# Output projection of an attention block from plain fp32 operands instead of split fp32r pairs

### What does this kernel compute?

```python
mod = (_silu(c) @ wmod).reshape(c.shape[0], 6, 1, -1)
sa, ca, ga, sb, cb, gb = (mod[:, i] for i in range(6))   # ga, gb then clamped away from 0
h = _layernorm(x) * (1 + ca) + sa
x = x + ga * attn(h)
h = _layernorm(x) * (1 + cb) + sb
x = x + gb * ffn(h)          # shared expert + 16 experts, top 4 of a softmax router

def attn(x):
    q, k, v = x @ Wq, x @ Wk, x @ Wv          # 16, 4 and 4 heads of 128; q and k get rope
    probs = softmax(q @ k.T / sqrt(128) + causal)
    out = probs @ v                           # (batch, seq, 16 * 128)
    return out @ Wo                           # (2048, 256)
```

### What does the change do?

The tile `oT` becomes one plain fp32 copy and `wo` plain fp32 weights that DMAs write straight in. The residual subtraction of `oT` and the splits of Wo's pieces go, and `project_out` issues four plain fp32 matmuls a unit instead of 12 fp32r ones. The tile `spare` grows so that what follows in memory keeps its place. The split pieces ahead of the shared expert's are six instead of ten.

```diff
-SPLITS = 10
+SPLITS = 6
...
-            wo = at(scope, "wo", [P, 2, HEADS, HID], F32R)
+            wo = at(scope, "wo", [P, HEADS, HID], F32)
...
-            oT = at(scope, "oT", [P, 2, 2, SEQ], F32R)
-            spare = at(scope, "spare", [P, 1024], F32)
+            oT = at(scope, "oT", [P, 2, SEQ], F32)
+            spare = at(scope, "spare", [P, 1024 + 4096 + 512], F32)
...
-        splits = [piece_of(wk, wk_v, all_k), q4[0], q4[1], piece_of(wv, wv_v, all_k), q4[2], o4[0], q4[3], o4[1], o4[2], o4[3]]
+        splits = [piece_of(wk, wk_v, all_k), q4[0], q4[1], piece_of(wv, wv_v, all_k), q4[2], q4[3]]
...
-        BY_POOL = tuple([1, 5, 9] + list(range(SHARED_AT, EXPERTS_AT)) + [EXPERTS_AT + 1, EXPERTS_AT + 2])
+        BY_POOL = tuple([1] + list(range(SHARED_AT, EXPERTS_AT)) + [EXPERTS_AT + 1, EXPERTS_AT + 2])
...
+            for r in range(4):
+                sp.dma_start(wo[:, 4 * r:4 * r + 4, :], wo_v[:, 4 * r:4 * r + 4, :]).then_inc(in_wo[r], 16)
             sp.wait_ge(blank_ok, 2)
...
-                    pe.wait_ge(o_lo, u)
+                    pe.wait_ge(o_hi, u)
...
-                pe.wait_ge(o_lo, u + 1)
+                pe.wait_ge(o_hi, u + 1)
...
-                    wait_split(pe, O_SPLIT[p // 2])
+                    pe.wait_ge(in_wo[p // 2], 16)
                 for j in range(2):
                     for t in range(NT):
-                        for n, (os, ws) in enumerate(PASSES):
-                            mm = nc.tensor.matmul(y_ps[:, t, :], oT[:, os, j, t * P:(t + 1) * P], wo[:, ws, 2 * p + j, :],
-                                                  start=(p == 0 and j == 0 and t == 0 and n == 0),
-                                                  stop=(p == UNITS - 1 and j == 1 and n == 2), skip_group_check=True)
+                        mm = nc.tensor.matmul(y_ps[:, t, :], oT[:, j, t * P:(t + 1) * P], wo[:, 2 * p + j, :],
+                                              start=(p == 0 and j == 0 and t == 0), stop=(p == UNITS - 1 and j == 1), skip_group_check=True)
...
-                nc.scalar.activation(oT[:, 0], o_ps[:, :, :], ACT.Copy).then_inc(o_hi, 1)
+                nc.scalar.activation(oT[:, :, :], o_ps[:, :, :], ACT.Copy).then_inc(o_hi, 1)
...
-            def o_rest(b, p):
-                u = UNITS * b + p
-                dve.wait_ge(o_hi, u + 1)
-                nc.vector.tensor_tensor(oT[:, 1], o_ps[:, :, :], oT[:, 0].bitcast(F32), ALU.subtract).then_inc(o_lo, 1)
...
-                    if p > 0:
-                        o_rest(b, p - 1)
-                    elif not first:
-                        o_rest(b - 1, UNITS - 1)
```

More of the change, by code:

```diff
@@ L220, in build @@
         raw_in = [sem(f"raw_in{i}") for i in range(RAW)]
+        in_wo = [sem(f"in_wo{i}") for i in range(4)]
         c_step, mod_cols, cols_out, gates_step, diag_ok, mod_rows, rows_out = (sem(n) for n in (
@@ L232, in build @@
         s_ok, max_ok, exp_ok, rsum_ok, norm_ok = (sem(n) for n in ("s_ok", "max_ok", "exp_ok", "rsum_ok", "norm_ok"))
-        pT_ok, pT_hi, pT_lo, o_ok, o_hi, o_lo = (sem(n) for n in ("pT_ok", "pT_hi", "pT_lo", "o_ok", "o_hi", "o_lo"))
+        pT_ok, pT_hi, pT_lo, o_ok, o_hi = (sem(n) for n in ("pT_ok", "pT_hi", "pT_lo", "o_ok", "o_hi"))
         d_ok, y_read, x1_ok = (sem(n) for n in ("d_ok", "y_read", "x1_ok"))
@@ L265, in build @@
         all_k = slice(0, KV * HD)
-        o4 = [(wo_v[:, 4 * r:4 * r + 4, :], wo[:, :, 4 * r:4 * r + 4, :], 4) for r in range(4)]
-        splits = [piece_of(wk, wk_v, all_k), q4[0], q4[1], piece_of(wv, wv_v, all_k), q4[2], o4[0], q4[3], o4[1], o4[2], o4[3]]
+        splits = [piece_of(wk, wk_v, all_k), q4[0], q4[1], piece_of(wv, wv_v, all_k), q4[2], q4[3]]
         K_SPLIT, V_SPLIT = 0, 3
-        Q_SPLIT = [1, 2, 4, 6]
-        O_SPLIT = [5, 7, 8, 9]
+        Q_SPLIT = [1, 2, 4, 5]
         SHARED_AT = SPLITS
@@ L1016, in batch @@
                     if first and p == 1:
-                        split_hi(6)
-                    if first and p in (0, 1, 3, 4):
-                        split_hi({0: 5, 1: 7, 3: 8, 4: 9}[p])
+                        split_hi(5)
                     if last and p in (4, 5):
@@ L1529, in batch @@
                         q_times_cos(ab, ap)
-                    if first and p < 4:
-                        split_lo((4, 6, 7, 8)[p])
+                    if first and p < 2:
+                        split_lo((4, 5)[p])
                     if first and p == 0:
@@ L1561, in _ @@
             act_rest(0)
-            o_rest(b, UNITS - 1)
             product(1)
@@ L1744, in batch @@
                         add_x(b - 1)
-                    if first and p == 5:
-                        split_lo(9)
                     if first and p in (1, 3, 5, 6):
@@ L1765, in batch @@
                         split_lo(SHARED_AT + p - 4)
-                    if first and p == 0:
-                        split_lo(5)
             for b in range(BATCH):
```

### What did one profiled run look like?

The page is one execution under the profiler, slowest core; times in us unless marked ns, Lnnn a source line. Parts: engine busy times, 40 slices in busy tenths (PEclk is TensorE's granted clock), DMA queues, the critical chain, the costliest instruction groups (busy, mean ns, idle before and its releaser), DMA issues.

```text
span 503.6 us, 9870 instructions
## 1 busy us (share of the span) xinstructions
PE 418.0 (83%) x2923; PEld 380.3 (76%) x2923; DVE 380.7 (76%) x983; ACT 282.0 (56%) x781; POOL 314.9 (63%) x262
## 2 busy tenths in 40 slices
PE   3696798999997998998999889996688999999800
PEld 3686687899887887987889767785577899999700
DVE  4968888878988789988888886475888866666426
ACT  3535766676675464756567643662658756555400
POOL 2656577858566469865599943739035577777723
PEclk9979999999999899999999999998889999999955
DMA  8711159999940000100001131313669788778574
GB/s 262 273 43 43 43 186 346 338 339 340 333 150 2 0 24 24 46 1 3 1 34 36 56 86 55 111 44 104 211 198 240 141 131 134 131 131 130 69 212 143
DMA packets 55451, 65.35 MB, mean 130 GB/s; under 512 B 3560, under 2 KB 48744, under 8 KB 55400
## 3 DMA queue, kind: packets, MB, share of 16 engines
q1 hardware_dynamic: 47096, 54.04, 35.0%
q0 software_dynamic: 8304, 10.69, 13.1%
HBM read 29.09 MB, written 35.62 MB: 129 GB/s over the span
## 4 chain that ended last, share of the span: by engine, by line
PE 35%; DVE 26%; issue 13%; ACT 11%; POOL 9%; DMA 4%; SPq 1%; DVEq 0%; ACTq 0%; POOLq 0%
PE bank L637 9%; PE bank L661 6%; POOL x_rows L1704 3%; PE bank L457 3%; PE bank L540 3%; PE bank L649 2%; DVE oT L1235 2%; DVE nmax L1215 2%; ACT work L922 2%; POOL work L1683 2%; DVE work L1182 2%; ACT work L902 2%; PE bank L604 2%; PE bank L623 2%; DVE pT L1229 1%
## 5 line engine op out<-in xcount | busy, mean ns | idle before, releaser
L1718 POOL DMA_INDIRECT sums<-out_of,ids x47 | 73.2, 1557 | 35.1 <-ACT out_of L1070 27.2
L1683 POOL TENSOR_TENSOR work<-work,rsum 128x768 f32<-128x768 f32 x32 | 47.1, 1472 | 71.5 <-DVE rsum L1223 71.4
L540 PE MATMUL bank<-wo,oT 128*128 128x256 f32 x384 | 53.8, 291 | 13.6 <-DVE oT L1235 13.5
L637 PE MATMUL bank<-w_all,xT 128*128 x282 | 58.0, 342 | 5.7 <-DVE xT L1422 5.1
L540 PEld LDWEIGHTS bank<-wo,oT 128*128 128x128 f32 x384 | 49.4, 195 | 16.2 <-DVE oT L1235 15.9
L457 PE MATMUL bank<-hT,wq 128*128 128x256 f32 x384 | 55.2, 296 | 0.2 <-DVE work L1182 0.2
L457 PEld LDWEIGHTS bank<-hT,wq 128*128 128x128 f32 x384 | 50.5, 199 | 1.3 <-issue 1.0
L637 PEld LDWEIGHTS bank<-w_all,xT 128*128 128x128 f32 x282 | 45.3, 193 | 8.1 <-issue 8.0
L661 PE MATMUL bank<-w_all,aT 88*128 x282 | 45.2, 296 | 0.0
L1665 POOL TENSOR_TENSOR work<-work,sinT 128x512 f32<-128x512 f32 x32 | 44.5, 1392 | 0.3 <-ACT work L902 0.3
L1668 POOL TENSOR_TENSOR work<-work 128x512 f32<-128x512 f32 x32 | 42.3, 1323 | 3.7 <-DVE work L1182 1.3
(11 more groups left out here) (206 smaller groups left out, 1110.5 us busy)
## 6 DMA issues: line engine op xcount, KB each, us to landing
x_rows<-blank SPq DMA_DIRECT2D x4, 4968.0 KB, 36.8
x_of_tile<-x_rows SPq DMA_DIRECT2D x47, 138.0 KB
raw<-gate_up_dram SPq DMA_DIRECT2D x10, 512.0 KB
sums<-blank SPq DMA_DIRECT2D x3, 1152.0 KB, 9.6
summed<-sums SPq DMA_DIRECT2D x12, 256.0 KB, 4.9
raw<-down_dram SPq DMA_DIRECT2D x8, 352.0 KB
raw<-wq_dram SPq DMA_DIRECT2D x4, 512.0 KB
raw<-wo_dram SPq DMA_DIRECT2D x4, 512.0 KB
```

The lines of the kernel that those rows point to most:

```text
L540: mm = nc.tensor.matmul(y_ps[:, t, :], oT[:, os, j, t * P:(t + 1) * P], wo[:, ws, 2 * p + j, :], start=(p == 0 and j == 0 and t == 0 and n ...
L637: mm = nc.tensor.matmul(gu_ps[t % 2], xT[:, t % 2, xsel, kc, :], w_gu[:, e, ws, kc, :, :].rearrange("p e g n -> p (e g) n"), start=(k == 0 ...
L1683: nc.gpsimd.tensor_tensor(e, e, by, ALU.mult).then_inc(norm_ok, 1)
L1718: nc.gpsimd.indirect_dma_start(sums_d[t % SUMS][:, :], bass.IndirectOffsetOnAxis(ids[:, t % IDS:t % IDS + 1], 0), out_of[:, t % 4, :], Non ...
```

### How long did it take before?

| | |
|---|---|
| median of 3 runs | 508.44 us (507.94 to 509.6) |
| profiled execution, time / span | 505.37 / 503.6 us |
| busy: PE (TensorE) / DVE (VectorE) | 418.0 (83%) / 380.7 us (76%) |
| busy: POOL (GpSimd) / ACT (ScalarE) | 314.9 (63%) / 282.0 us (56%) |
| the chain that ended last | PE 35%, DVE 26%, issue 13%, ACT 11%, POOL 9%, DMA 4% |
| output projection, L540 | x384 matmuls, 53.8 us busy, 13.6 us idle before |
| mean granted TensorE clock | 0.955 of full speed |

### What happened to the run time?

Run time went down by 2.9%.

The changed kernel takes 492.67 us (median of 4 runs, 489.01 to 494.97) against 508.19 us for the kernel before, run beside it (504.89 to 509.6). The ratio is 0.9708, 95% interval [0.9669, 0.9747]: 15.5 us faster, where 4 us were forecast and the range began at 497 us.

The account below looks back on a forecast made before the run. TensorE, VectorE and GpSimd were taken to set the pace in turns from about 25 to 305 us; 5 us gained, about 2 lost and 1 gained made some 4 us less, 504.4 us, range 497 to 512 us.

Parts of the forecast that it names:

- Four plain fp32 matmuls take 1.72 us against 1.44 us: Output projection of each of 32 attention units: 0.28 us more a unit, 9 us over all, all on TensorE.
- In the first batch 5 us gained: First batch of attention units, where VectorE holds up TensorE: 5 us gained.
- From 95 to 140 us 2 us lost, as TensorE is full: Attention from 95 to 140 us, TensorE 98% busy: about 2 us lost, six units at 0.28 us.
- From 140 to 305 us the removed idle time and the freed VectorE about balance the added 5 us, with 1 us left over: Attention from 140 to 305 us: removed idle time and freed VectorE offset 5 us of added TensorE time, 1 us gained.
- Nothing after 305 us changes: Kernel after the attention units, from 305 us on: no change in time.
- The waits only move to the next instruction: Rival: TensorE limits every attention unit, most of the added 9 us shows, 514 us; chance of slower 0.26.

### Why the prediction missed: added TensorE time was charged in full and freed VectorE time at almost nothing

The change made the kernel 15.5 us faster (508.19 to 492.67 us, ratio 0.9708 [0.9669, 0.9747]), and the main cause is that VectorE's residual subtraction of the attention output is gone. Put back into the changed kernel together with TensorE's wait for it, the kernel took 504.18 us, so 11.5 of the 15.5 us hang on that one operation a unit. By the lead over the kernel before, read where a unit's product with v ends, it is 12.7 of 14.8 us. It counts in two ways:

- **As a wait.** With the subtraction kept and only the projection freed of it (the next product with v still waits), the kernel took 497.61 us: 6.6 us less at the same instructions on every engine. VectorE's queue ran in order, and ahead of the subtraction stood the routing of the batch before (`nth` 1.13 us, `pick` 1.40 us in the sixteenth of 32 units of the run with the wait). TensorE stood idle 2.53 us there, its granted clock was then 0.63 over four microseconds (part of them at 1.2 GHz, the lower level), and freed of the wait it was 1.00. How much this costs depends on `pick`: in the twenty-fourth unit of the same run it took 0.29 us, TensorE was idle 1.41 us, the clock stayed at 1.00, and the unit took 9.7 instead of 12.3 us. How often a long `pick` comes over many executions no run here shows.
- **As work.** An operation of the same length added to VectorE in the changed kernel, reading PSUM and waited for by nobody itself, brought it from 492.67 to 498.12 us: 5.4 us for 22 us of VectorE time. GpSimd's rope product took 1358 ns in both, so it is not GpSimd being slowed beside it. By the lead 3.3 of 4.8 us arise in the six units in which the routing of the batch before stands in VectorE's queue, and 0.1 us in ten units without it.

The two prices come from comparisons whose kernel before moved between 505.3 and 508.2 us, so the split between them is good to some 3 us; that both are over zero is shown. Taking operation and remaining wait out of the freed kernel, from 497.61 to 492.67 us, gives 4.9 us, near the 5.4 us of the work alone. The rest is the Wo pieces: with their splits dropped alone the kernel took 501.63 us against 506.21, 4.6 us, all of it in the first batch. Against this stand the plain fp32 matmuls: 2.5 us while the wait was kept (504.18 against 501.63 us), and nothing to 2 us without it (490.8 us with 12 fp32r matmuls in their place). The medians add up to 13.6 us, as they come from different comparisons; by the lead, 4.6 less 2.5 plus 12.7 us make the 14.8 us.

Step by step:

- *Four plain fp32 matmuls take 1.72 us against 1.44 us.* Right: 1.73 us on the chain. It was worked out from the gate matmul of 512 columns that the trace of before already held (0.86 us). "FP8 and Floating Point Precision" of the Trainium skill, section "TensorE Precision Notes", says that true fp32 makes four passes through the array; the trace comes near that: a plain matmul of 256 columns takes 0.43 us (1.73 / 4) and an fp32r one 0.12 us (1.44 / 12), 3.6 times less.
- *In the first batch 5 us gained.* The lead there is 5.1 us, as forecast, but the forecast gave it no parts. Dropping the splits alone already gives 4.6 us; the subtraction's end (2.3 us, from a lead of 2.8 us with it to 5.1 us without) and the plain matmuls (1.8 us, from 4.6 to 2.8 us) nearly cancel here.
- *From 95 to 140 us 2 us lost, as TensorE is full.* The direction was right, the size too large: the lead fell from 5.3 us at the seventh unit to 4.6 us at the thirteenth.
- *From 140 to 305 us the removed idle time and the freed VectorE about balance the added 5 us, with 1 us left over.* This is the step that failed: the lead grew by 10.2 us there, from 4.6 to 14.8 us. Two terms were mis-sized. The 5 us of added TensorE time were charged in full, but they cost 0.2 us: with the subtraction and its waits kept, the lead went from 4.67 to 4.58 us with the 12 fp32r matmuls and from 2.35 to 2.05 us with the plain ones. Nor did 12 fp32r matmuls in the changed kernel let the lead grow more there (8.1 us). TensorE waited in these batches (about 91% busy), which may be why; it is not shown, as in the first batch, with TensorE 90% busy in the kernel without the splits, the plain matmuls did cost 1.8 us. The removed idle time and the freed VectorE together were put at some 6 us, 1 us more than the added 5, and gave 10 us: the lead fell by 0.3 us with the subtraction and its waits, grew by 6.0 us with the projection freed and by 10.2 us without the subtraction. The idle time that TensorE showed before the projection here was 7.5 us, so the wait was not much out of size. VectorE's freed time was, valued at almost nothing because GpSimd's chain "is not shortened": an operation of that length put back took 4.2 of these 10.2 us. Some 2.6 us of the 10 come with the long `pick` in the sixteenth unit of the kernel before, a matter of chance as far as is known; 7.6 us are left, against 1 us forecast. Many of the links between the other engines pass through VectorE's queue (maxima, reciprocals, the splits of q, k and `pT`), so an operation ahead of them can delay the next softmax, and GpSimd's product with it; this link is read from the program, and no run took it apart.
- *Nothing after 305 us changes.* The lead fell from 14.8 to 12.9 us behind the attention; with one profiled execution of each kernel this is not told from chance.
- *The waits only move to the next instruction.* That was the strongest way to the other side, at 514 us. Some moved: the product with v waits 2.8 us for VectorE where it waited 1.0 us. The 13.5 us ahead of the projection went to zero all the same.

What stays open is how the gain divides in single units. In the one that gained most, 3.6 us, idle time, lower clock and a `pick` of 0.29 instead of 1.40 us come together. With the splits alone dropped, subtraction and wait in place, the same unit had the short `pick` and gained 2.6 us, so some 1 us is left for the change. Why `pick` was long in the one and short in the other was not tested.

### What carries over to other kernels?

Where engines take turns, price an operation on an in-order queue by what stands behind it, not by the idle time in front of its reader alone: here, behind 140 us, 7.5 us of shown idle time and 13 us of work on an engine 76% busy were worth 10.5 us. Do not charge added work in full to an engine that waits in that stretch, nor take it for free: some 5 us more on a TensorE about 91% busy cost 0.2 us behind 140 us, but in the first batch, 90% busy, 2.3 us more cost 1.8 us. A lead read from one execution can hold a chance event, so compare the same units of several kernels. An operation that stands in for a removed one must read the same kinds of memory, or it measures its own collisions.

### What did the runs show of the hardware that was not expected?

- A VectorE subtraction of 128x512 fp32 with both sources in SBUF, running beside GpSimd's products, took 678 ns at best, 1150 ns on the mean and 3721 ns at worst, and GpSimd's rope product rose from 1358 to 1467 ns. With one source in PSUM it took 669 to 682 ns throughout. "SBUF — State Buffer" of the Trainium skill, section "Who interferes with whom", says that a VectorE instruction with two SBUF inputs contends with a GpSimd instruction that reads SBUF, and that one with at most one does not, outside of the two-port modes; both traces agree. `pick`, a comparison of 128x128 with both sources in SBUF that starts within 0.01 us of GpSimd's rope addition, took 0.29 us in one batch and 1.40 us in another, and the addition 1.42 to 1.43 or 1.26 us.
- One TensorE wait of 2.53 us was followed by a granted clock of 0.63 over four microseconds, in which six k matmuls took 1.84 instead of 0.98 us and 12 q matmuls 2.20 instead of 1.60 us. From the projection's start to the next product with v it took 5.53 us (162.09 to 167.62), and 4.85 us (156.39 to 161.24) with 0.61 us of idle time in it at full clock: 1.3 us lost beside the wait itself. In the kernel before the same unit shows the same (2.53 us of idle time, clock 0.59); in the changed kernel it is absent. Where the same wait lasted 1.41 us, in the twenty-fourth unit of both kernels, the clock stayed at 1.00.
